# Two adder-convolution layers with attention and a mixture of experts: where TensorE makes the next chunk's convolution

## The diff under test

`TAP_AT` gives, for each of the nine convolution matmuls of a piece, the quad ahead of which it runs, counted from the first. Before, it is (0, 2, 5, 7, 10, 12, 15, 17, 20), one matmul between two quads at a time. After, all nine run together, ahead of the thirteenth quad. The copies of the finished piece and of its sum, and the summing matmul, stay at their quads. The number of instructions is the same.

```diff
 FIRST_PIECE, PIECE_EVERY = 20, 32
-TAP_AT = tuple(5 * n // 2 for n in range(TAPS))
+TAP_AT = (12,) * TAPS
 KEEP_AT, SUM_AT, KEEP_SUM_AT = 24, 26, 29
```

## The program it belongs to

```python
# x: (32, 128, 28, 28) float32
def shift_conv(x, w):                     # 3x3, power-of-two weights, pad 1
    return lax.conv_general_dilated(x, shift_quant(w), window_strides=(1, 1),
                                    padding=[(1, 1), (1, 1)], dimension_numbers=('NCHW', 'OIHW', 'NCHW'))

def adder_conv(x, w):                     # 3x3: out[o] = -sum |patch - w[o]|
    p = patches.reshape(N, Ck, H * W)
    def per_channel(wc):
        return -jnp.sum(jnp.abs(p - wc[None, :, None]), axis=1)
    out = lax.map(per_channel, w.reshape(Cout, Ck))
...
    out = adder_conv(shift_conv(x, w_shift1), w_add1)
    out = jax.nn.relu(batchnorm(out, bn1_gamma, bn1_beta))
    out = adder_conv(shift_conv(out, w_shift2), w_add2)
    out = batchnorm(out, bn2_gamma, bn2_beta)
    x = jax.nn.relu(out + residual)
# then, on 784 tokens of 128 channels an image: linear attention and a top-2 mixture of 8 experts
```

## The kernel as it stood

| | |
|---|---|
| time, median of 3 (lowest to highest) | 23764.28 us (23748.66 to 23766.32) |
| the profiled execution's own time, and its span | 23754.9 us, 23753.1 us |
| PE (TensorE) busy | 23326.9 us, 98% |
| DVE (VectorE) busy | 22393.8 us, 94% |
| ACT (ScalarE) busy | 21611.5 us, 91% |
| ACT idle before its tiles (L461), most of it until PE's quads (L580) | 956.1 us, 936.7 us of it |
| DVE idle before its max tiles (L376), most of it until PE's quads | 739.0 us, 642.8 us of it |
| PE idle before its quads' matmuls (L580) | 87.7 + 39.8 us |
| mean granted TensorE clock | 0.989 of full speed |

### Profiler output for the unedited kernel

One profiled execution on the slowest core, in us unless ns is written; L12 is line 12 of the kernel. 1 busy time (PEld: TensorE's weight loads), 2 busy tenths in 40 slices (PEclk: granted clock), 3 DMA queues, 4 the chain that ended last, 5 costly groups with the idle time before them and its releaser, 6 DMA issues. The chain is left out here.

```text
span 23753.1 us, 523506 instructions
## 1 busy us (share of the span) xinstructions
PE 23326.9 (98%) x239444; PEld 9000.7 (38%) x239444; DVE 22393.8 (94%) x14754; ACT 21611.5 (91%) x9419; POOL 141.8 (1%) x177
## 2 busy tenths in 40 slices
PE   9999999999999999999999999999999999999898
PEld 3333333333333333343333333333333333344466
DVE  8999999999999999998999999999999999999766
ACT  8999999999999999998999999999999999999533
POOL 0000000000000000000000000000000000000000
PEclk9999999999999999999999999999999999999999
DMA  0000000000000000000000000000000000000100
GB/s 9 1 7 1 7 1 2 7 1 7 1 7 1 2 7 1 4 1 12 1 1 7 1 7 1 7 1 1 7 1 7 1 7 1 2 4 1 21 24 24
DMA packets 264857, 127.31 MB, mean 5 GB/s; under 512 B 246504, under 2 KB 247792, under 8 KB 260720
## 3 DMA queue, kind: packets, MB, share of 16 engines
q1 hardware_dynamic: 262768, 95.01, 2.6%
HBM read 54.56 MB, written 38.54 MB: 4 GB/s over the span
## 5 line engine op out<-in xcount | busy, mean ns | idle before, releaser
L461 ACT ACTIVATE l_act_ring<-l_y,l_wadd 128x3024 f32<-128x3024 f32 (+2 forms) x7680 | 20905.9, 2798 | 956.1 <-PE l_psum L580 936.7
L580 PE MATMUL l_psum<-l_dve_ring,l_strip 128*32 128x432 f32 (+3 forms) x121856 | 20940.9, 523 | 87.7 <-DVE l_dve_ring L385 74.1
L580 PE MATMUL l_psum<-l_act_ring,l_strip 128*32 128x432 f32 (+3 forms) x107520 | 20887.4, 526 | 39.8 <-ACT l_act_ring L461 39.8
L376 DVE TENSOR_SCALAR l_dve_ring<-l_y,l_wadd 128x2916 f32<-128x2916 f32 (+2 forms) x8704 | 14908.2, 1770 | 739.0 <-PE l_psum L580 642.8
L580 PEld LDWEIGHTS l_psum<-l_act_ring,l_strip 128*32 128x32 f32 x107520 | 6829.9, 110 | 6843.0 <-issue 6614.4
L580 PEld LDWEIGHTS l_psum<-l_dve_ring,l_strip 128*32 128x32 f32 x121856 | 6957.4, 110 | 6486.5 <-issue 5693.8
L385 DVE SCALAR_TENSOR_TENSOR l_dve_ring<-l_y,l_wadd,l_dve_ring 128x2916 f32<-128x2916 f32 x2048 | 6658.8, 3251 | 18.1
L557 PE MATMUL l_psum<-l_xin,l_wq 128*128 128x432 f32 (+1 forms) x1764 | 868.0, 574 | 0.0
L1159 ACT ACTIVATE t_scaled<-t_psum,t_gate 112x128 f32<-112x128 f32 x896 | 256.3, 370 | 394.5 <-PE t_psum L1286 394.5
L1057 DVE SCALAR_TENSOR_TENSOR t_t<-t_psum,t_gate,t_t 112x128 f32<-112x128 f32 x896 | 313.5, 350 | 297.5 <-PE t_psum L1286 273.5
L1286 PE MATMUL t_psum<-t_w_expert,t_norm_b_ch 128*112 128x512 f32 x896 | 437.3, 611 | 93.3 <-ACT t_scaled L1159 61.2
(11 more groups left out here) (143 smaller groups left out, 3069.4 us busy)
## 6 DMA issues: line engine op xcount, KB each, us to landing
l_xin<-x SPq DMA_DIRECT2D x32, 392.0 KB, 7.7
kept<-l_xin SPq DMA_DIRECT2D x8, 1568.0 KB, 5.5
l_xin<-kept SPq DMA_DIRECT2D x8, 1568.0 KB, 6.7
kept<-l_xin SPq DMA_DIRECT2D x32, 392.0 KB, 17.1
t_conv_in<-kept SPq DMA_DIRECT2D x32, 392.0 KB, 3.1
t_x_in<-x SPq DMA_DIRECT2D x32, 392.0 KB, 3.8
out<-t_out_ch SPq DMA_DIRECT2D x32, 392.0 KB, 2.4
l_act_ring<-w_shift SPq DMA_DIRECT2D x2, 576.0 KB, 3.7
```

The costliest lines, as they stand in the source:

```text
L376: made = dve.tensor_scalar(tile, window(y[parity], tap), w_of(g, j, tap), None, ALU.max)
L461: act.activation(tile_of(act_ring, ACT_SLOT[t], tap), window(y[parity], tap), ACT.Abs, bias=w_of(g, j, tap), scale=-1.0).then_inc(act_tile ...
L580: done = pe.matmul(bank_out(g, tap, b), pick(j, 0 if maker == "a" else 1), bank_in(tile, tap, b), start=False, stop=False, skip_group_chec ...
```

## Timing with the edit

Faster: a run takes 0.67% less time than it did.

The kernel with the lump takes 23600.80 us (median of 6; 23594.69 to 23609.25), against 23762.18 us for the kernel before (median of 6): ratio 0.9933, 95% interval 0.9921 to 0.9946, or 161 us less.

A forecast was written before the change was run, and what follows sets the result against it. The prediction took TensorE to set the pace in the adder layers: 243 us saved on shape changes, less some 40 us for new waits, from 23762.18 us before, gave 23560 us, range 23490 to 23760.

The forecast's parts named there:

- The main cause: Adder layers, convolution matmuls between quads: about 0.31 us of each single is shape change, paid once in place of nine times.
- The saving on TensorE: Convolution matmuls grouped per piece: 8 x 0.31 = 2.5 us a piece, 243 us over 98 pieces.
- the allowance for new waits of TensorE: TensorE waiting on its makers in the adder layers: some 40 us added back against the saving.
- the share of busy time over a whole piece: Adder layers: a piece then lasts 169.5 us, while VectorE still needs 166.45 and ScalarE 164.61.
- took the rings as long enough: During the lump: VectorE's seven slots hold over three quads, ScalarE's five about two and a half, carrying most of it.
- The feared other side: At the lump: full rings, both makers idle, then VectorE's rate; 173.4 us a piece, 137 us more, 23900 us; slower 0.12.

## Review

### Why the prediction was right, and where its sizes were off

**The result was forecast as faster, at 23560 us with a range of 23490 to 23760; it is 23600.8 us.** The main cause is the one forecast. A piece's nine convolution matmuls have 128 columns of weights, the quads' matmuls 32, four of them side by side, and each change between the two costs TensorE time in which it adds nothing. Nine singles cost 9.63 us a piece, the lump of nine 6.95 us, so a change there and back costs 2.68 / 8 = 0.34 us. With the nine in two lumps, of five and four, they cost 7.29 us and in three lumps of three 7.62 us, nearly the same step for each further lump. The time follows the number of changes, not the place or the unbroken run.

**A control lies in the kernel itself.** The matmul that sums a finished piece (L564) also comes between two quads, but has 32 columns of weights, as the quads have. In the trace after the change nothing stops for it:

```profile
3090.12 0.44 PE L580 MATMUL l_psum<-l_dve_ring,l_strip 128*32 128x324 f32 x1
3090.36 0.54 PE L564 MATMUL l_psum<-l_y,l_ones 128*32 128x448 f32 x1
3090.38 0.56 PE L580 MATMUL l_psum<-l_dve_ring,l_strip 128*32 128x448 f32 x1
3090.38 0.56 PE L580 MATMUL l_psum<-l_act_ring,l_strip 128*32 128x448 f32 x1
3090.39 0.56 PE L580 MATMUL l_psum<-l_dve_ring,l_strip 128*32 128x448 f32 x1
```

Three of the next quad's first four matmuls start 0.02 to 0.03 us behind it and run beside it; only the fourth falls back, by the 0.75 us of two passes of 448 columns, 0.37 us each. So one more matmul between two quads brings no border; the change of width does. The Trainium skill has this on its page "TensorEngine Tiling (Array Packing)", section "Key Properties": "Mode switching requires drain: Changing tiling mode (not just tile) drains the TensorE". The trace agrees: weight loads, hidden under the matmul ahead within the lump, start at a border only together with their own matmul, after 0.55 to 0.70 us without a load.

**The saving on TensorE was a little too small.** It was put at 0.31 us a switch, read from one single, and 243 us in all. The mean of the nine gave 0.34 us, 2.68 us a piece and 263 us over 98 pieces.

**The step that was off by most is the allowance for new waits of TensorE: 40 us forecast, 110 us measured** (1.56 us of waits a piece in place of 0.44, times 98). It is why the time came out at the slow side of 23560; the larger saving hid 20 of the 70 us by which it was too small, and that was luck. The allowance was not worked out from a row. The prediction looked at the share of busy time over a whole piece, where VectorE has the least left (166.45 of 172 us, ScalarE 164.61), and took the rings as long enough. What counts is the cycle of eight quads, in which the tiles' order repeats, and what a ring can hold. With nothing in its way TensorE sums a cycle in 40.25 us. ScalarE's 15 tiles take 40.4 us back to back, by the ends of its tiles, and its copies of a piece and of its sum take 1.13 us a piece on top. So in a cycle without a convolution matmul ScalarE falls back, and it would have to make that good during the lump. But its ring holds five tiles: just behind the lump they were full, and it idled 4.69 us and soon 1.82 us more, waiting for slots. From the second cycle behind the lump on, its tiles for the quad that needs three of them came late, by 0.48 to 0.60 us a time.

VectorE falls back faster: in the last chunk of a layer, which has no convolution, it holds TensorE to 41.44 us a cycle. Yet its ring of seven carried it: in the median piece with the lump its last tile for a quad was ready 9 us ahead of the end of the quad before just behind the lump, and still 1.9 us ahead at the least. Only in the first piece of some chunks did TensorE wait for it, ahead of the lump, twice for 1.17 us.

**That ScalarE is the cause is shown from three sides.** With the last 4 rows of ScalarE's tiles left out, which makes them 3% shorter, all of TensorE's waits within the median piece vanish, and the kernel takes 23478.25 us. With a sixth slot taken from VectorE's ring the waits for ScalarE in layer one fall from 151 to 6, and its tiles for the first two quads that had waited behind the lump are there in time though VectorE holds nothing up before them; ahead of the next lump VectorE, with six slots, takes over the delay, and the kernel takes 23704.10 us. With three lumps of three, each 2.5 us long, the waits are the 58 of the kernel before, the loss is gone and most of the gain kept: 23556.63 us, less than the 23600.80 us of the one lump. Shorter pauses and pauses in more of the cycles come together in that run; which of the two counts was not separated.

**The feared other side did not come.** It had both rings full when the lump comes, both makers idle through all of it and VectorE setting the pace behind it, at 173.4 us a piece. A piece lasts 170.24 us: both makers work through the lump (3183.14 to 3189.94), ScalarE to 3190.6 and VectorE to 3192.57, since they have fallen behind by then.

### What to carry to other kernels

Group matmuls of one shape where TensorE packs several narrow ones side by side: read the cost of a switch from the gap between the last start of one shape and the first of the next, less the usual distance, and multiply by the switches, not by the matmuls. Then size and place the groups by the rings of those who feed it: here pauses of 2.5 us in three of four cycles brought no new wait, and one pause of 6.95 us turned into waits some quads later, at the quad that needs most tiles of one maker. Compare the makers with the summing engine over one cycle without a pause, together with what their rings hold, and not by their busy share over the whole.

### What the runs showed of the hardware that was not expected

The switch costs nearly the same however long the run of wide matmuls is (0.33 to 0.34 us with runs of one, three, four, five and nine), and a single narrow matmul of the quads' own width between two quads stops nothing: three matmuls of the next quad start 0.02 to 0.03 us behind it, and it costs its two passes of 448 columns, 0.75 us. And the maker that is slower over a cycle need not be the one that is late: VectorE needs 41.44 us for its tiles of a cycle and ScalarE 40.4, but VectorE has seven slots and ScalarE five.
